# Expert slots gathered by an inverse list instead of scattered, with PSUM copies in the scan

## What was changed

In the scan ACT copies the decay factors and silu(z) of a chunk into PSUM beside the scales, and DVE reads them there. The MLP's scales are loaded and combined inside the scan. The experts' front normalises straight into the kept tile, leaves the affinities in PSUM, and has ACT make the payload, which is stored in token order. From each token's slot a one-hot row and a one-hot slot tile are made; 16 matmuls accumulate, for every slot, the token's number and whether it is filled. GpSimd gathers each slot tile with an indirect DMA by that list. 23 slot tiles are used instead of 24, and the loops of the slot stage are straight code. The table's clearing and the token column are gone.

```diff
@@ scan
             def scales_out(c):
-                p.after(a, "b_scaled_dve", c - 1)
-                nc.scalar.activation(scale_bank, p.es[:, LEV + 2 - BY_DVE:LEV + 2, c, :], ACT.Copy).then_inc(S("b_scales_out"), 1)
+                if c == 1:
+                    p.after(a, "b_decayed", 0)
+                if c >= 2:
+                    p.after(a, "b_gated", c - 2)
+                if c < NT - 1:
+                    nc.scalar.activation(scale_bank, p.es[:, LEV + 2 - BY_DVE:LEV + 2, c + 1, :], ACT.Copy)
+                    ins = nc.scalar.activation(decay_bank, p.cd[:, c, :], ACT.Copy)
+                if c:
+                    ins = nc.scalar.activation(z_bank, p.sz[:, c - 1, :], ACT.Copy)
+                ins.then_inc(S("b_scales_out"), 1)
...
-                nc.vector.tensor_tensor(ys[:, k, :], tm[:, k, 0, :], p.sz[:, c, :], ALU.mult).then_inc(S("b_gated"), 1)
+                p.after(v, "b_scales_out", c + 1)
+                nc.vector.tensor_tensor(ys[:, k, :], tm[:, k, 0, :], z_bank, ALU.mult).then_inc(S("b_gated"), 1)
...
-                                            per_row(p.cd[:, c, :], HD), ALU.mult).then_inc(S("b_decayed"), 1)
+                                            per_row(decay_bank, HD), ALU.mult).then_inc(S("b_decayed"), 1)
@@ experts, front: sync, tensor
+                for n in range(2):
+                    sp.wait_ge(S("payload_set"), (n + 1) * NT // 2)
+                    p.load(sp, "rows_kept", p.rows.rearrange("(c p) d -> p c d", p=P)[:, p.half(n), :], pay[:, p.half(n), :])
...
+                t.wait_ge(S("tile_hot"), 1)
+                for c in range(NT):
+                    if c % 4 == 0:
+                        t.wait_ge(S("row_hot"), c // 4 + 1)
+                    ins = nc.tensor.matmul(pn[:, 0:2 * USED], row_hot[:, c, :], tile_hot[:, c, :, :].rearrange("p a q -> p (a q)"),
+                                           start=(c == 0), stop=(c == NT - 1))
@@ experts, front: vector
-                    p.normalise(p.x, p.xn[:, k, :], c).then_inc(S("f_normed"), 1)
-                    p.after(v, "f_normed", c)
-                    nc.vector.tensor_copy(tile(x4, c), p.xn[:, k, :]).then_inc(S("f_kept"), 1)
+                    p.normalise(p.x, x4[:, c, :], c).then_inc(S("f_normed"), 1)
...
-                    nc.vector.tensor_copy(tile(aff, c), pa[:, k, 0:E]).then_inc(S("f_aff_out"), 1)
...
-                nc.vector.tensor_scalar(gate[:], top[:], -87.0, None, ALU.max).then_inc(S("aff_bounded"), 1)
...
+                nc.vector.tensor_scalar(gate[:], top[:], -87.0, None, ALU.max).then_inc(S("aff_bounded"), 1)
...
-                nc.vector.tensor_copy(slot[:], slot_f[:]).then_inc(S("slots_ready"), 1)
+                step(nc.vector.tensor_scalar(slot_tile[:], slot_f[:], 1.0 / P, 0.5 / P - 0.5, ALU.mult, ALU.add))
...
+                step(nc.vector.tensor_tensor(tile_hot[:, :, 1, :], tiles[:, 0:USED].unsqueeze(1).to_broadcast([P, NT, USED]),
+                                             per_row(slot_tile[:], USED), ALU.is_equal))
+                nc.vector.tensor_tensor(tile_hot[:, :, 0, :], tile_hot[:, :, 1, :], per_row(numbers, USED), ALU.mult).then_inc(S("tile_hot"), 1)
+                for n in range(4):
+                    some = slice(4 * n, 4 * n + 4)
+                    nc.vector.tensor_tensor(row_hot[:, some, :], row_iota[:].unsqueeze(1).to_broadcast([P, 4, P]),
+                                            per_row(slot_f[:, some], P), ALU.is_equal).then_inc(S("row_hot"), 1)
...
+                v.wait_ge(S("slots_numbered"), 1)
+                nc.vector.tensor_copy(take[:], pn[:, 0:USED]).then_inc(S("sources_ready"), 1)
@@ experts, front: GpSimd, and the slot stage
-                for c in range(NT):
-                    g.indirect_dma_start(p.slots, bass.IndirectOffsetOnAxis(ap=slot[:, c:c + 1], axis=0),
-                                         pay[:, c, :], None).then_inc(S("scattered"), 16)
-                g.wait_ge(S("scattered"), 16 * NT)
...
+                def gathered(n):
+                    if n >= 4:
+                        p.after(g, "s_turned", n - 4)
+                    g.indirect_dma_start(xs[:, n % 4, :], None, p.rows,
+                                         bass.IndirectOffsetOnAxis(ap=take[:, n:n + 1], axis=0)).then_inc(S(f"slot_in{n % 4}"), 16)
+
+                g.wait_ge(S("rows_kept"), 32)
+                g.wait_ge(S("sources_ready"), 1)
+                for n in range(3):
+                    gathered(n)
+                g.wait_ge(S("targets_ready"), 1)
+                for n in range(USED):
+                    if n < USED - 3:
+                        gathered(n + 3)
                     p.after(g, "s_out", n)
-                    g.indirect_dma_start(p.routed, bass.IndirectOffsetOnAxis(ap=tok[n % 2][:], axis=0),
+                    g.indirect_dma_start(p.routed, bass.IndirectOffsetOnAxis(ap=give[:, n:n + 1], axis=0),
                                          ys[:, n % 2, :], None).then_inc(S(f"returned{n % 2}"), 16)
```

More of the change, by code:

```diff
@@ L54 @@
 SL = NT + E
+USED = SL - 1
 ROUTE = ((0, P), (P, P + E), (P + E, P + E + SL), (P + E + SL, P + E + SL + NT),
@@ L293, in program @@
         p.mlp_up = p.sb(ctx, "mlp_up_weights", [P, 2 * F])
+        p.scales = p.sb(ctx, "hidden_scales", [P, 4, FB])
+        p.half_s1 = p.sb(ctx, "half_s1", [P, FB])
+        p.s12 = p.sb(ctx, "s1_s2_half", [P, FB])
         with ExitStack() as m:
@@ L318, in program @@
         p.route = p.sb(ctx, "route_consts", [P, ROUTE[-1][1]])
-        p.clear = p.sb(ctx, "clear_slots", [P, SL, D + 1])
-        p.slots = nc.dram_tensor("slots", (SL * P, D + 1), F32, kind="Internal").ap()
+        p.rows = nc.dram_tensor("rows", (T, D), F32, kind="Internal").ap()
         p.routed = nc.dram_tensor("routed", (T + SL * P, D), F32, kind="Internal").ap()
@@ L640, in scan @@
         scale_bank = p_es[:, 0:BY_DVE * H].rearrange("p (l h) -> p l h", h=H)
+        decay_bank, z_bank = p_es[0:N, BY_DVE * H:(BY_DVE + 1) * H], p_es[:, DI:2 * DI]
         p_y = p.ps(s, "y_psum", [P, 512])
@@ L662, in _ @@
         def _(sp):
+            for j, name in enumerate(["w1_s", "w2_s", "h1_s", "h2_s"]):
+                p.load(sp, "scales_in", p.scales[:, j, :], p.i[name])
             p.load(sp, "w_out_in", wo[:], p.i["L0_attn_W_out"].rearrange("(j p) d -> p j d", p=P))
@@ L698, in _ @@
             for c in range(NT):
-                if c < NT - 1:
-                    scales_out(c + 1)
+                scales_out(c)
                 if c >= 2:
@@ L710, in _ @@
                     p.layer_scaled(a, 0, slice(2 * j, 2 * j + 2))
+            scales_out(NT)
             y_out(NT - 2)
@@ L865, in _ @@
                 body(c, c % 2)
+            v.wait_ge(S("scales_in"), 64)
+            p.link(v, nc.vector.tensor_scalar(p.half_s1[:], p.scales[:, 0, :], 0.5, None, ALU.mult), "dve_step")
+            nc.vector.tensor_tensor(p.s12[:], p.half_s1[:], p.scales[:, 1, :], ALU.mult).then_inc(S("silu_scales"), 1)
             mixer_eps(p, v, 0)
@@ L960, in _ @@
             late(1, "h1")
-            for j, name in enumerate(["w1_s", "w2_s", "h1_s", "h2_s"]):
-                p.load(sp, "scales_in", scales[:, j, :], i[name])
-            p.load(sp, "scales_in", s3[:], i["L0_ffn_w3_s"].unsqueeze(0).to_broadcast([P, D]))
+            p.load(sp, "w3_scale_in", s3[:], i["L0_ffn_w3_s"].unsqueeze(0).to_broadcast([P, D]))
             late(2, "h2")
@@ L1181, in out @@
             def out(g):
+                if g == 0:
+                    v.wait_ge(S("w3_scale_in"), 16)
                 v.wait_ge(S("d_down"), g + 1 + LEAD)
@@ L1538, in experts @@
         ends = p.sb(s, "expert_ends", [P, 6, E])
-        before = p.sb(s, "ends_before", [1, SL, E])
+        before = p.sb(s, "ends_before", [1, USED, E])
         slot_f = p.sb(s, "slot_float", [P, NT])
-        owner_f = p.sb(s, "owner_float", [1, SL])
-        slot = s.enter_context(nc.sbuf_tensor("slot", [P, NT], U32))
-        owner = s.enter_context(nc.sbuf_tensor("owner", [1, SL], I32))
+        slot_tile = p.sb(s, "slot_tile", [P, NT])
+        owner_f = p.sb(s, "owner_float", [1, USED])
+        owner = s.enter_context(nc.sbuf_tensor("owner", [1, USED], I32))
+        row_iota = p.sb(s, "row_numbers", [P, P])
+        row_hot = p.sb(s, "row_hot", [P, NT, P])
+        tile_hot = p.sb(s, "tile_hot", [P, NT, 2, USED])
+        spare = p.sb(s, "spare_numbers", [P, USED])
+        take = s.enter_context(nc.sbuf_tensor("slot_source", [P, USED], U32))
+        give = s.enter_context(nc.sbuf_tensor("slot_target", [P, USED], U32))
         vecs = p.sb(s, "expert_vecs", [P, E, D + 2 + FB])
-        upto, rank, tiles, numbers, _ = (p.route[:, lo:hi] for lo, hi in ROUTE)
+        upto, rank, tiles, numbers, unfilled = (p.route[:, lo:hi] for lo, hi in ROUTE)
         with ExitStack() as b:
             pt = p.ps(b, "e_xt_psum", [P, 2, 512])
-            pa = p.ps(b, "aff_psum", [P, 2, 512])
+            pa = p.ps(b, "aff_psum", [P, 512])
```

(180 more changed lines are left out.)

40 lines of the change are left out of this document (4 added, 36 removed).

## The program it belongs to

```python
# scan, per chunk
cdec = jnp.exp(cum[:, :, -1, :])
def step(S, inp):
    cd, s = inp
    return (cd[..., None, None] * S + s, S)
...
y = (y_intra + y_inter).reshape(B, T, D_INNER)
y = _rms(y * jax.nn.silu(z))
return y @ W_out

# experts
aff = jax.lax.stop_gradient(x) @ centroids.T
assign = jnp.argmax(aff, axis=1)
onehot = jax.nn.one_hot(assign, E, dtype=x.dtype)
xhat = (x - mu) * jax.lax.rsqrt(var + LN_EPS)
xn = xhat[None, :, :] * ln_g[:, None, :] + ln_b[:, None, :]
h = jax.nn.relu(jnp.einsum('etd,efd->etf', xn, w1) + b1[:, None, :])
y = x[None, :, :] + jnp.einsum('etf,edf->etd', h, w2) + b2[:, None, :]
alpha = jax.nn.sigmoid(x @ centroids.T)
out = jnp.einsum('te,etd->td', onehot, a * y + (1.0 - a) * x[None, :, :])
```

## Where the time went without the edit

| what | us |
|---|---|
| time, median of 3 (lowest to highest) | 690.86 (688.17 to 691.82) |
| profiled execution: its time, its span | 688.4, 686.4 |
| one steady chunk of the scan | 10.06 |
| DVE add of 64x256 with one operand in PSUM (L851), of 128x256 (L859), mean | 0.412, 0.425 |
| one pass of the term matmuls (L767), mean as modelled | 0.379 |
| DVE copy to the kept tile (L1628), of the affinity (L1651), mean | 0.236, 0.165 |
| slot numbers ready (L1689 starts) | 578.46 |
| first scatter starts, SyncE's first read of a slot tile is issued | 579.56, 602.75 |
| last stretch without PE | 664 to 686.4 |

### Profiler output for the unedited kernel

How to read it: one execution, slowest core, us unless ns; L and a number is a source line. 1 busy time by engine, 2 the same in 40 slices (tenths; PEclk the granted TensorE clock), 3 DMA queues, 4 the chain that set the end, 5 groups by cost and what they waited for, 6 DMA issues and landing times. The chain is left out here.

```text
span 686.4 us, 8664 instructions
## 1 busy us (share of the span) xinstructions
PE 523.3 (76%) x2654; PEld 421.9 (61%) x2654; DVE 439.2 (64%) x1076; ACT 228.7 (33%) x544; POOL 273.2 (40%) x268
## 2 busy tenths in 40 slices
PE   4957519999998997468999999478699853079860
PEld 2633217788887785346888888367598842068850
DVE  4549986999999995675344340689532175057647
ACT  2783400111212221364224433340257441034443
POOL 0005741787886785254141621220002014714433
PEclk9987858999999998589999999779799955579995
DMA  7000010000000000500000000650000010111123
GB/s 238 1 0 0 0 38 1 2 0 1 1 1 0 1 1 0 154 1 0 1 1 0 0 0 0 251 93 1 0 1 1 1 33 8 54 40 54 55 66 95
DMA packets 21699, 20.53 MB, mean 30 GB/s; under 512 B 4512, under 2 KB 18976, under 8 KB 21280
## 3 DMA queue, kind: packets, MB, share of 16 engines
q1 hardware_dynamic: 20384, 17.49, 8.5%
q0 software_dynamic: 1280, 2.63, 1.2%
HBM read 14.85 MB, written 5.26 MB: 29 GB/s over the span
## 5 line engine op out<-in xcount | busy, mean ns | idle before, releaser
L767 PE MATMUL terms_psum<-x_scaled,scores 128*128 128x256 f32 x512 | 117.6, 384 | 1.0 <-DVE terms L859 1.0
L767 PEld LDWEIGHTS terms_psum<-x_scaled,scores 128*128 128x128 f32 x512 | 96.5, 193 | 13.5 <-issue 1.3
L659 POOL TENSOR_TENSOR x_scaled<-x_heads,source_scale 128x512 f32<-128x512 f32 x62 | 71.5, 1185 | 9.0 <-PEq L127 9.0
L246 POOL TENSOR_TENSOR x_res<-x_res,layer_out 128x128 f32<-128x128 f32 x48 | 21.8, 486 | 109.4 <-ACT layer_out L239 109.3
L1012 PE MATMUL hidden_psum<-hidden_high,mlp_weights_high 128*128 128x512 f32 x128 | 52.2, 408 | 6.1 <-ACT gelu_out L1083 2.4
L1012 PE MATMUL hidden_psum<-hidden_low,mlp_weights_high 128*128 128x512 f32 x128 | 51.2, 400 | 0.0
L1012 PE MATMUL hidden_psum<-hidden_high,mlp_weights_low 128*128 128x512 f32 x128 | 51.0, 399 | 0.0
L1814 ACT ACTIVATE expert_hidden<-slot_up_psum,slot_vecs 128x128 f32<-128x128 f32 x96 | 27.4, 367 | 63.2 <-PE slot_up_psum L1777 63.2
L659 DVE TENSOR_TENSOR x_scaled<-x_heads,scale_psum 128x512 f32<-128x512 f32 x75 | 46.0, 680 | 0.0
L650 POOL TENSOR_TENSOR terms<-terms 128x768 f32<-128x768 f32 x15 | 27.2, 1815 | 44.0 <-DVE terms L833 44.0
L1894 POOL DMA_INDIRECT routed<-slot_out,slot_token x24 | 23.7, 987 | 41.8 <-DVE slot_out L1854 41.8
(11 more groups left out here) (280 smaller groups left out, 1256.8 us busy)
## 6 DMA issues: line engine op xcount, KB each, us to landing
expert_w<-in_ew1T SPq DMA_DIRECT2D x1, 2048.0 KB, 8.8
expert_w<-in_ew2T SPq DMA_DIRECT2D x1, 2048.0 KB, 13.2
slots<-clear_slots SPq DMA_DIRECT2D x1, 1548.0 KB, 10.7
slot_rows<-slots SPq DMA_DIRECT2D x24, 64.5 KB, 1.8
x_res<-in_L_attn_x SPq DMA_DIRECT2D x4, 256.0 KB, 3.9
level_mask<-in_level_masks SPq DMA_DIRECT2D x1, 1024.0 KB, 10.6
mlp_late_weights<-in_h1T SPq DMA_DIRECT2D x1, 1024.0 KB, 5.3
mlp_late_weights<-in_h2T SPq DMA_DIRECT2D x1, 1024.0 KB, 7.5
```

The source lines that it names most:

```text
L246: self.nc.gpsimd.tensor_tensor(self.x[:, c, :], self.x[:, c, :], self.ao[:, c, :], ALU.add).then_inc(self.sem("x_added"), 1)
L659: return engine.tensor_tensor(heads(xs[:, k, level, :]), heads(p.xb[:, c, :]), e, ALU.mult)
L767: nc.tensor.matmul(p_terms[:, l, :], gm[:, k, j, r, :], xs[:, k, j, r * DI:(r + 1) * DI], start=(n == 0), stop=(n == len(parts) - 1))
```

## Timing with the edit

Faster: a run takes 1.2% less time than it did.

The changed kernel took 682.62 us (median of 4 runs, 680.18 to 683.98) against 691.34 us (4 runs, 688.17 to 692.39) for the kernel before beside it: a ratio of 0.9878, 95% interval 0.9834 to 0.9921.

What follows compares the result with a forecast made beforehand. The prediction took DVE to bound the scan by a little, PE after the change, and POOL's issues the slot stage. It summed 18 + 5 - 1 = 22 us saved, giving 669 us, range 660 to 679.

Steps and rivals of the forecast that it cites:

- The slot stage: Experts' slot loop: POOL's two indirect DMAs, 2.52 us a slot, become the bound; 2 to 4 us lost, about offset by the dropped slot.
- The strongest other way: Slot loop: pairs of indirect DMAs take 3.6 us a slot, 24 us lost, kernel near 694 us; slower had chance 0.03.
- The front of the experts: Before the first slot: copies and slow gate bound go, some 11 us new work; slot 0 reaches PE 18 us earlier.
- The scan: Scan chunks: DVE bounds by a little, PE needs about 9.7 us; PSUM operands keep 0.35 us a chunk, about 5.

## Afterwards

### Why the prediction missed

The main cause of the measured outcome is a loop through the order of issue in the slot stage. The new front brings the first slot tile to PE 17.1 us sooner, but the slots then go at 3.10 us each instead of 2.32, and 16.1 us are lost again. The gather of a slot three ahead stands in GpSimd's queue behind a scatter that waits for a result, and on PE (TensorE) the next product down (the second of a slot's two) stands behind the turn (the transpose) of the gathered slot; two slots take one loop of about 6.4 us. With the gathers issued four slots ahead and nothing else changed the kernel took 669.2 us instead of 682.6; with two slots ahead it took 759.2 us (one run).

Point by point:

- **The slot stage: this step failed.** It said that GpSimd, with two indirect DMAs of 1.26 us a slot, would become the bound at 2.52 us, and that this would cost about what the dropped slot gives back, so that the sum lost 1 us by it; it lost 16.1 us. It counted the length of the issues and not what each issue waits for. The issues were sized rightly: with gathers four ahead the pace was 2.54 us a slot, and the stage took 63.3 us (583.4 to 646.7) against 59.5 before, 3.8 us more and not 1; the pace before had been 2.32 us a slot and not the 2.4 that the prediction read. As changed it took 75.6 us. The strongest other way that the prediction named, 3.6 us a slot with a wait for gathers among its reasons, came nearest to it, without naming the loop; the pace rose to 3.10 and not to 3.6, and it was given too little weight. A chain drawn through the queues, scatter to gather to turn to product down to scatter, with times from the trace of the kernel before would have shown it. As an estimate: 1.26 us for the scatter, 1.8 us (that of the direct reads) or more for the landing, 0.3 for the turn, 1.1 for the product and 0.6 to the next scatter are 5.1 us for two slots before any gather is slow, already as long as two times 2.52.
- **The front of the experts: right.** 18 us were forecast for the copies that go, the slow bound on the gate, the 16 scatters in a row and the new one-hot products; 17.1 us were measured. The parts fit too: up to the slot numbers 5.7 us went (26.0 from the last value product, against 31.7; 6 us were forecast), what is new between the slot numbers and the first indirect DMA took 10.9 us more (12.0 against 1.1; some 11 were forecast, and the 32 passes on PE were 7.0 of it), and from the first indirect DMA to the first slot on PE 22.3 us went (2.8 against 25.1).
- **The scan: the sum fitted by chance, the reason was wrong.** The prediction said that DVE bounds a chunk by a little, that PE needs about 9.7 us, and that PSUM copies bring 0.35 us a chunk, 5 us in all. DVE did get 1.1 us lighter a chunk, but a steady chunk took 10.13 us before and after, with DVE now waiting 1.1 us in each for PE: PE was the bound there all along. The estimate of PE came from one run of 20 term matmuls; where the other 0.4 us a chunk go was not traced. With the whole of this part alone, PSUM copies and the MLP's scales moved into the scan, the kernel gained 4.4 us; with only the scales moved, 5.4 us.
- **The MLP's scales: left out of the sum.** They carried those 5 us. In the kernel before, a four-element product on VectorE waited 3.06 us for a load that it did not need and took another 3.57 us, with ScalarE 4.9 us behind it. By the two traces the 5.0 us at the end of the attention are made up of 0.9 us lost up to the end of the scan, 3.0 won from there to the first hidden product, 1.6 across the hidden products (median 389 ns each, against 393), 0.5 up to the attention's first value product and 0.8 in the attention. Why the last three came is open.
- **The tail** from the last scatter on was 22.2 us before and 22.4 after; nothing had been forecast for it.

### What to carry to other kernels

When two kinds of DMA share one in-order issuing engine, price the loop and not only the issues: follow one item from the issue that waits for a result, through the issue behind it, its landing, and each engine that handles the new item before the old one, back to the next result. The loop's length divided by the number of items it spans is a pace of its own, and one more item of prefetch is cheap: here the same four buffers sufficed, and with gathers four ahead no gather waited in the trace for a buffer to come free. And where two engines both look full, lighten neither before the period of the loop has been compared with the work of each; the one whose end is modelled may be the true bound, as TensorE was in the scan.

### What the runs showed of the hardware that was not expected

- A DVE instruction on 128x4 elements took 3.57 us beside a POOL instruction of 4.52 us and ended with it (290.92 and 290.89 us); moved into the scan it took 1.80 us, again as long as the POOL instruction beside it (1.81 us). The gate's bound on 128x16, 2.02 us beside POOL's payload product, took 0.17 us once that product was gone. The Trainium skill, "SBUF — State Buffer", section "Who interferes with whom", says that DVE in a two-port mode and GpSimd take a shared pair of ports for a whole instruction and that the later one blocks. In the three pairs the DVE instruction started later and ended with the POOL one (the third at 571.60 and 571.58 us), which agrees; that they ran in a two-port mode no trace shows.
- The decay product, 1.19 us from SBUF alone in the steady scan, took 0.41 us with its factor in PSUM; the gate went from 0.85 to 0.41 us. But in the kernel before both also took 0.41 us from SBUF in a chunk where POOL was idle beside them (at 216.21 and 216.99 us). So what went with the operand in PSUM was time lost beside POOL, by these rows, and not work of DVE.
- An indirect gather of 128 rows of 512 bytes landed 2.4 to 3.6 us after its issue, median 2.7; SyncE's direct read of a slot tile of nearly the same size had landed after 1.7 to 3.0, median 1.8. The Trainium skill, "DMA: Bandwidth & Descriptors", section "Anatomy of one DMA", fits a GpSimd DMA with 2.0 us plus bytes / 436e3; for 65,536 bytes that is an estimate of 2.15 us. Every gather here took longer, so the measured 2.7 us is the figure to use.
- With gathers two ahead PE, busy 30.29 of 54 us, was granted 0.53 of its full clock; in the changed kernel, at 37.57 of 54 us, 0.97. In the loop's steps on PE the product down took 1.72 us at the first of these clocks and 0.91 at the second.
